# A tokenizing convolution computed as three half-length sub-convolutions

**Profile.** One profiled execution on the slowest core, in us unless ns is written; L12 is line 12 of the kernel. 1 busy time (PEld: TensorE's weight loads), 2 busy tenths in 40 slices (PEclk: granted clock), 3 DMA queues, 4 the chain that ended last, 5 costly groups with the idle time before them and its releaser, 6 DMA issues.

```text
span 642.8 us, 13827 instructions
## 1 busy us (share of the span) xinstructions
PE 468.4 (73%) x5100; PEld 294.6 (46%) x5100; DVE 396.4 (62%) x1522; ACT 304.0 (47%) x656; POOL 167.1 (26%) x239
## 2 busy tenths in 40 slices
PE   4799999999997436888888888888877666555200
PEld 2344444444442124566666666665655535445200
DVE  4753554554544413699998889999998633744420
ACT  0123323323223136688888778888886562211000
POOL 2000000000000000003333333333333352777773
PEclk9899999999997557899998889999999656955555
DMA  4051121121200000001111111111000017211000
GB/s 157 16 187 42 41 82 42 47 76 42 69 13 0 2 25 10 14 7 42 41 42 35 35 35 35 35 36 34 25 24 23 21 33 230 95 39 34 23 18 1
DMA packets 26435, 29.06 MB, mean 45 GB/s; under 512 B 5255, under 2 KB 20853, under 8 KB 26112
## 3 DMA queue, kind: packets, MB, share of 16 engines
q1 hardware_dynamic: 21584, 23.32, 11.9%
q0 software_dynamic: 4352, 4.47, 2.5%
q10 hardware_dynamic: 432, 0.38, 0.2%
HBM read 15.01 MB, written 17.69 MB: 51 GB/s over the span
## 4 chain that ended last, share of the span: by engine, by line
PE 47%; DVE 17%; ACT 13%; POOL 12%; issue 8%; DMA 2%; SPq 0%; DVEq 0%; POOLq 0%; ACTq 0%
POOL out L404 10%; PE pair L440 9%; PE pair L520 3%; ACT L784 3%; ACT L779 3%; PE pair L529 3%; PE pair L601 3%; PE pair L454 3%; DVE state L991 3%; PE pair L511 2%; PE pair L464 2%; PE pair L557 2%; PE pair L458 2%; PE pair L468 2%; PE pair L480 2%
## 5 line engine op out<-in xcount | busy, mean ns | idle before, releaser
L440 PE MATMUL pair<-xin,wconv 128*128 128x470 f32 x256 | 114.2, 571 | 8.6 <-DMA ssm_out<-in_ssm_out 8.6
L440 PEld LDWEIGHTS pair<-xin,wconv 128*128 128x128 f32 x256 | 49.8, 195 | 63.1 <-issue 54.6
L391 POOL DMA_INDIRECT slots<-pay,slot x64 | 68.9, 1076 | 23.0 <-issue 14.6
L372 POOL TENSOR_SCALAR pay<-cst 128x4 int32<-128x4 f32 x16 | 4.6, 290 | 270.0 <-DVE pay L1143 269.1
L404 POOL DMA_INDIRECT out<-res,u x56 | 54.6, 976 | 28.9 <-issue 16.8
L520 PEld LDWEIGHTS pair<-qs,k 128*32 128x32 f32 x2560 | 30.9, 114 | 59.9 <-DVE near L1085 48.4
L520 PE MATMUL pair<-qs,k 128*32 128x32 f32 x2560 | 40.3, 201 | 23.5 <-DVE near L1085 23.4
L557 PE MATMUL pair<-u,wqkav 128*128 128x470 f32 x96 | 49.5, 601 | 3.2 <-ACT q L790 3.2
L978 DVE TENSOR_TENSOR u<-pair,rstd 128x470 f32<-128x470 f32 x16 | 10.4, 648 | 60.3 <-ACT rstd L728 60.3
L683 PE MATMUL pair<-wexp_c,ut 128*128 128x128 f32 x128 | 24.6, 353 | 26.9 <-DVE res L1236 26.2
L376 POOL TENSOR_SCALAR r_over<-r_rank 128x4 f32<-128x4 f32 x16 | 7.8, 488 | 137.0 <-DVE r_rank L1130 137.0
(11 more groups left out here) (228 smaller groups left out, 1115.3 us busy)
## 6 DMA issues: line engine op xcount, KB each, us to landing
slots<-empty SPq DMA_DIRECT2D x12, 393.0 KB, 3.6
xin<-in_x SPq DMA_DIRECT2D x15, 249.0 KB, 2.9
u<-slots SPq DMA_DIRECT2D x14, 262.0 KB, 4.1
wsel<-in_we SPq DMA_DIRECT2D x32, 64.0 KB, 2.7
out<-plain SPq DMA_DIRECT2D x16, 128.0 KB
out<-plain SPq DMA_DIRECT2D x16, 107.0 KB
wexp<-in_wexp SPq DMA_DIRECT2D x1, 1024.0 KB, 5.0
bexp<-in_bexp SPq DMA_DIRECT2D x1, 1024.0 KB, 7.1
```

The lines of the kernel that those rows point to most:

```text
L391: pool.indirect_dma_start(out=slots, out_offset=bass.IndirectOffsetOnAxis(ap=slot[zp][:, m:m + 1], axis=0), in_=pay[zp][:, m, :], in_offse ...
L440: mm = pe.matmul(psH[par][:, 0:W], wconv[:, j, :], xin[par][:, :, 2 * j:2 * j + L], start=(j == 0), stop=(j == TAPS - 1))
```

**Starting point.**

| what | value |
|---|---|
| median of 3 runs | 639.82 us (639.6 to 641.34) |
| profiled execution | 644.57 us, span 642.8 us |
| TensorE busy, whole span | 468.4 us (73%) |
| VectorE, ScalarE, GpSimd busy | 396.4, 304.0, 167.1 us |
| convolution passes (line 440) | 256, 114.2 us busy |
| one pass of 470 columns, full clock | 0.56 us from its start to its end |
| one pass of 235 columns (line 511) | 0.36 us, 0.73 us at most |
| VectorE at 126 to 130.5 us: vin, u2, scan, h, state, D term, sum of u2 | 0.65, 0.64, 1.13, 0.62, 0.64, 0.70, 0.64 us |
| ScalarE, an activation of 470 columns | 0.56 to 0.65 us |

**Task.**

```python
PATCH_SIZES = [4, 8, 16]
min_len = seq_len - max(PATCH_SIZES) + 1          # 235
embs = []
for p, W, b in zip(PATCH_SIZES, Ws, bs):
    idx = jnp.arange(min_len)[:, None] + jnp.arange(p)[None, :]
    win = x[:, idx, :]
    Wk = W.reshape(-1, p, d)
    embs.append(jnp.einsum('blpd,hpd->blh', win, Wk) + b)
out = jnp.stack(embs, axis=1).mean(axis=1)
return out + pos[:, :min_len, :]
```

**Change tried.** Position t = 2m + s of a sequence is now kept as phase s and index m. With even and odd taps of the weights, the convolution is three sub-convolutions of four products each: D uses the difference of odd and even weights on the odd phase, A uses the even weights on the sum of both phases, O the odd weights on the sum of the odd phase and the next even one. Even outputs are A + D, odd outputs are O - D. The two sums of x are made on GpSimd, the difference of weights once on VectorE, and VectorE places D with the position embedding first and adds A or O to it later. The order of work on TensorE and VectorE is changed with it; the two norms now share one PSUM bank for their variances, and the units overlap by one more step.

```diff
@@ -39,7 +39,9 @@
 U = B // BU
 NTOK = B * L
 TAPS = PATCH // 2
-XT = S_IN - 1
+XT = S_IN // 2 - 1
+LE = (L + 1) // 2
+LO = L // 2
 N_STATE = 64
 E = 16
...
         h = sb("h", [P, U * NT * P])
         u2 = sb("u2", [P, NTOK])
-        xin = [sb(f"xin{i}", [P, BU, XT]) for i in range(2)]
+        xin = [sb(f"xin{i}", [P, BU, 2, XT]) for i in range(2)]
...
@@ -190,9 +192,13 @@
         rest_ut = [sb(f"rest_ut{i}", [P, 2, P]) for i in range(2)]
         rest_res = [sb(f"rest_res{i}", [P, P]) for i in range(2)]
 
+        sums = [t[:, 0:2 * BU * XT].rearrange("p (s b t) -> p s b t", s=2, b=BU) for t in qs]
+        wdiff = plain[0]
+        pos_c = [ffn[:, 0:BU * LE].rearrange("p (b t) -> p b t", b=BU),
+                 ffn[:, BU * LE:W].rearrange("p (b t) -> p b t", b=BU)]
+
         pair = [pb(f"pair{i}", 2) for i in range(4)]
-        psH0, psC, psV, psB, psY, psC2, psV2, psH1 = [p[:, i, :] for p in pair for i in range(2)]
-        psH = [psH0, psH1]
+        psA, psC, psV, psB, psY, psC2, psD, psO = [p[:, i, :] for p in pair for i in range(2)]
         bk = [p[:, i, :] for p in pair for i in range(2)]
         near_ps, far_ps = pair[1], pair[2]
...
@@ -268,7 +274,8 @@
             def load_x(k, par):
                 u = 2 * k + par
                 need(sp, "conv_done", u - 1)
-                sp.dma_start(xin[par][:, :, :], ins["x2"][:, bass.ds(u * BU, BU), :]).then_inc(s[f"x{par}"], 16)
+                need(sp, "sums_ready", u - 1)
+                sp.dma_start(xin[par][:, :, :, :], ins["x2"][:, bass.ds(u * BU, BU), :, :]).then_inc(s[f"x{par}"], 16)
 
             def prefill(c):
                 sp.dma_start(slots.rearrange("(p c m) r -> p c m r", p=P, c=FILLS)[:, bass.ds(c, 1), :, :]
...
@@ -362,6 +369,15 @@
             for t in rest_res:
                 pool.memset(t[:, :], 0.0).then_inc(s["pads_ready"], 1)
             pool.wait_ge(s["pads_ready"], PADS)
+
+            for u in range(U):
+                xe, xo = xin[u % 2][:, :, 0, :], xin[u % 2][:, :, 1, :]
+                own = sums[u % 2]
+                pool.wait_ge(s[f"x{u % 2}"], 16 * (u // 2 + 1))
+                need(pool, "conv_done", u - 1)
+                pool.tensor_tensor(own[:, 0, :, :], xe, xo, ALU.add)
+                pool.tensor_tensor(own[:, 1, :, 0:XT - 1], xo[:, :, 0:XT - 1], xe[:, :, 1:XT], ALU.add)\
+                    .then_inc(s["sums_ready"], 1)
 
...
@@ -435,19 +451,32 @@
                 else:
                     pe.wait_ge(s[f"x{par}"], (u - par) * 8 + 16)
 
-            def conv(u, par, a, b):
+            def conv_d(u, par):
+                for j in range(TAPS // 2):
+                    mm = pe.matmul(psD[:, 0:BU * LE].rearrange("p (b t) -> p b t", b=BU), wdiff[:, j, :],
+                                   xin[par][:, :, 1, 2 * j:2 * j + LE], start=(j == 0), stop=(j == TAPS // 2 - 1))
+                mm.then_inc(s["conv_d"], 1)
+
+            def conv_a(par, a, b):
                 for j in range(a, b):
-                    mm = pe.matmul(psH[par][:, 0:W], wconv[:, j, :], xin[par][:, :, 2 * j:2 * j + L],
-                                   start=(j == 0), stop=(j == TAPS - 1))
-                if b == TAPS:
+                    mm = pe.matmul(psA[:, 0:BU * LE].rearrange("p (b t) -> p b t", b=BU), wconv[:, 2 * j, :],
+                                   sums[par][:, 0, :, 2 * j:2 * j + LE], start=(j == 0), stop=(j == TAPS // 2 - 1))
+                if b == TAPS // 2:
+                    mm.then_inc(s["conv_a"], 1)
+
+            def conv_o(par, a, b):
+                for j in range(a, b):
+                    mm = pe.matmul(psO[:, 0:BU * LO].rearrange("p (b t) -> p b t", b=BU), wconv[:, 2 * j + 1, :],
+                                   sums[par][:, 1, :, 2 * j:2 * j + LO], start=(j == 0), stop=(j == TAPS // 2 - 1))
+                if b == TAPS // 2:
                     mm.then_inc(s["conv_done"], 1)
 
             def body(u, par):
                 v, y = u - 1, u - 2
                 if live(u):
                     x_wait(u, par)
-                    need(pe, "h0", u - 1)
-                    conv(u, par, 0, 2)
+                    need(pe, "pos_read", u)
+                    conv_d(u, par)
                 if live(v):
                     need(pe, "h0", v + 1)
                     need(pe, "u1_ready", v)
@@ -457,33 +486,36 @@
                     need(pe, "h1", y)
                     pe.matmul(psY[:, 0:W], ssm_out[:, :], state[:, :], start=True, stop=True).then_inc(s["y1"], 1)
                 if live(u):
-                    conv(u, par, 2, 4)
+                    need(pe, "sums_ready", u + 1)
+                    conv_a(par, 0, 2)
                 if live(y):
                     need(pe, "h1", y + 1)
                     need(pe, "u2_ready", y)
                     pe.matmul(psC2[:, 0:W], const("center"), seg(h, y), start=True, stop=True).then_inc(s["cen2"], 1)
                 if live(v):
                     need(pe, "sq1", v + 1)
-                    need(pe, "std1", v)
+                    need(pe, "std2_ready", v - 1)
                     pe.matmul(psV[:, 0:W], const("mean"), sq[:, :], start=True, stop=True).then_inc(s["var1"], 1)
                 if live(u):
-                    conv(u, par, 4, 6)
+                    conv_a(par, 2, 4)
+                    conv_o(par, 0, 1)
                 if live(y):
                     need(pe, "sq2_ready", y + 1)
-                    need(pe, "std2_ready", y)
-                    pe.matmul(psV2[:, 0:W], const("mean"), sq2[:, :], start=True, stop=True).then_inc(s["var2"], 1)
-                if live(u):
-                    conv(u, par, 6, 7)
+                    if live(v):
+                        need(pe, "std1", v + 1)
+                    pe.matmul(psV[:, 0:W], const("mean"), sq2[:, :], start=True, stop=True).then_inc(s["var2"], 1)
+                if live(u):
+                    conv_o(par, 1, 3)
                 if live(v):
                     need(pe, "u1_ready", v + 1)
                     need(pe, "vin_ready", v)
                     pe.matmul(psB[:, 0:W], ssm_in[:, :], u1[:, :], start=True, stop=True).then_inc(s["bu"], 1)
                 if live(u):
-                    conv(u, par, 7, 8)
+                    conv_o(par, 3, 4)
 
             pe.wait_ge(s["cst_in"], 16)
             pe.wait_ge(s["ssm_in_dma"], 32)
-            units(pe, body, 2)
+            units(pe, body, 3)
 
 
             gps = bk[0]
...
+                    act.activation(std2[:, :], psV[:, 0:W], ACT.Ln, bias=eps[:, :]).then_inc(s["std2_ready"], 1)
                     need(act, "std2_ready", y + 1)
                     need(act, "u2_ready", y)
                     act.activation(rstd2[:, :], std2[:, :], ACT.Exp, scale=-0.5).then_inc(s["rstd2_ready"], 1)
 
...
@@ -869,11 +901,31 @@
             def over_batches(ap):
                 return ap.rearrange("p (a t) -> p a t", a=1).to_broadcast([P, BU, L])
 
-            def residual(u, par):
-
+            def both(ps, n):
+                return ps[:, 0:BU * n].rearrange("p (b t) -> p b t", b=BU)
+
+            def over_pair(ap, n):
+                return ap.rearrange("p (a t) -> p a t", a=1).to_broadcast([P, BU, n])
+
+            def place(u):
+
+                need(dve, "conv_d", u + 1)
+                need(dve, "h0", u)
+                dve.scalar_tensor_tensor(pos_c[0], both(psD, LE), 1.0 / 3.0, over_pair(posb[:, 0:LE], LE),
+                                         ALU.mult, ALU.add)
+                dve.scalar_tensor_tensor(pos_c[1], both(psD, LE)[:, :, 0:LO], -1.0 / 3.0, over_pair(posb[:, LE:L], LO),
+                                         ALU.mult, ALU.add).then_inc(s["pos_read"], 1)
+
+            def even(u):
+                need(dve, "conv_a", u + 1)
+                need(dve, "pos_read", u + 1)
+                dve.scalar_tensor_tensor(two(seg(h, u))[:, :, 0:L:2], both(psA, LE), 1.0 / 3.0, pos_c[0],
+                                         ALU.mult, ALU.add)
+
+            def odd(u):
                 need(dve, "conv_done", u + 1)
-                dve.scalar_tensor_tensor(two(seg(h, u)), two(psH[par][:, 0:W]), 1.0 / 3.0, over_batches(posb[:, :]),
-                                     ALU.mult, ALU.add).then_inc(s["h0"], 1)
+                dve.scalar_tensor_tensor(two(seg(h, u))[:, :, 1:L:2], both(psO, LO), 1.0 / 3.0, pos_c[1],
+                                         ALU.mult, ALU.add).then_inc(s["h0"], 1)
 
             steps = [0]
...
@@ -889,8 +941,10 @@
             n1 = TAPS // 2 * P
             wc = wconv[:, :, :].rearrange("p j h -> p (j h)")
             then(dve.tensor_tensor(wc[:, 0:n1], wc[:, 0:n1], wconv1[:, :, :].rearrange("p j h -> p (j h)"), ALU.add))
-            dve.tensor_tensor(wc[:, 0:n1 // 2], wc[:, 0:n1 // 2], wconv0[:, :, :].rearrange("p j h -> p (j h)"),
-                              ALU.add).then_inc(s["conv_w"], 1)
+            then(dve.tensor_tensor(wc[:, 0:n1 // 2], wc[:, 0:n1 // 2], wconv0[:, :, :].rearrange("p j h -> p (j h)"),
+                                   ALU.add))
```

(58 more changed lines are left out.)

**Estimate beforehand.** TensorE was taken to set the pace between 30 and 200 us. From 640 us, fourteen units save 22.5 us, the start adds 2.5 and the end saves 1: 619 us, range 611 to 630.

**Effect.** The kernel now needs 3.1% less time.

The kernel after takes 620.84 us (620.5 to 621.23, four runs) against 640.48 us (639.6 to 641.34) for the kernel before: 0.969 of the time, 95% interval 0.967 to 0.971, or 19.6 us less.

The account below looks back on a forecast made before the run.

Parts of the forecast that it names:

- Columns set the price of a pass, and the loads hide: TensorE convolution: 24 short passes at about 0.198 us each, 0.19 us weight loads just hidden; 4.75 us per unit for 6.3.
- A period of 10.2 us: One unit (two batches) on TensorE: new period about 10.2 us instead of 11.82, 1.6 us less, for fourteen units.
- The wait of 0.45 us ahead of the output product of the state space: TensorE, each unit: scan and state come later, so this product waits about 0.45 us for VectorE.
- the wait for h: TensorE, each unit: the 0.50 us wait for h from VectorE goes, since h is now written before the scan.
- What was worth what: Per unit: convolution columns save 1.55 us; the 0.50 us wait for h goes, a wait of about 0.45 us comes.
- GpSimd has room: Sums on GpSimd: perhaps 1.2 us per unit, with a whole unit of time to run in.
- Start: First h on VectorE delayed 1.6 us by weight difference and four small operations; less unit 1 work ahead; about +2.5 us.
- End: Last unit: the last h is ready before the scan, giving about 1 us back.

**Why the prediction was right.**

The forecast was 619 us (611 to 630), and 620.84 us was measured. The main cause of the gain is that each unit of the first stage (two batches; 16 units in all) streams 5,648 columns instead of 7,520 through TensorE, which sets the pace there: 9.5 us of passes instead of 11.0. The period of a unit fell by as much, from 11.82 to 10.26 us, because the new order of work kept the waits from growing. With the passes of the new kernel stretched back to the old number of columns, all else as it is, the period was 11.07 us and the kernel took 634.2 us, 13.4 of the 19.6 us. With the columns alone cut in the old kernel the period was 10.70 us.

**Columns set the price of a pass, and the loads hide: right.** The forecast said 0.198 us per short pass and 4.75 us of convolution per unit; the passes came every 0.195 to 0.200 us. With 14 more passes and loads per unit for the same columns, the old kernel's period moved from 11.82 to 11.84 us, and its time (642.5 us against 641.21) did not change.

**A period of 10.2 us: right, 10.26.** The wait of 0.45 us ahead of the output product of the state space that the forecast named was there, at the forecast size if it is read from the starts of the products. Read in the same way, the wait for h that it replaced was 0.68 us and not 0.50. A new wait of 0.10 us ahead of the second centering, which the forecast did not have, and 0.10 us more for the slower first pass behind it make that up.

**What was worth what: the step that failed.** The forecast put 1.55 us of the period down to the columns, and let the two waits (0.50 us gone, 0.45 us new) nearly cancel, as if each were a cost of its own. Four kernels, with the old or the new order of work and with many or few columns, show that the waits depend on the columns, and that both waits end one chain of work on VectorE:

| period of a unit | 7,520 columns | about 5,650 columns |
|---|---|---|
| old order | 11.82 us | 10.70 us |
| new order | 11.07 us | 10.26 us |
| TensorE's passes alone | 11.0 us | 9.5 us |

In the old order the fewer columns are worth 1.12 us, not 1.57, and the wait for h grows from 0.50 to 0.96 us. With the old columns the new order alone is worth 0.75 us, as no wait is left. Together they bring 1.56 us, less than the sum: given the new order the columns are worth 0.81 us, and given the fewer columns the order 0.44. So there is no single split of the gain. The forecast needed old and new waits to be nearly equal. They were (about 0.8 us per unit in both kernels, the slower first passes counted in), but the old wait was longer than the forecast had it, and the new kernel has 0.2 us beside the wait that was forecast; that the two errors cancel is luck. The link is the stretch from the input product to the output product of the state space, which VectorE's chain sets: 4.72 us in the old order whatever the columns, 4.02 us in the new kernel. (With the new order and the old columns it is 4.22 us, which TensorE's own passes fill.) In the old order, what was saved inside the stretch (0.45 us) came back as waiting, and what was saved outside of it (1.12 us) shortened the period. When the second norm was put between the input of the scan and the scan, this stretch grew to 4.27 us, and the period by the same 0.26 us. Moving only the write of h ahead of the scan in the old kernel shifted the wait from one product to the next (0.50 us to 0.41 us) and gave 0.09 us per unit and no measurable time (639.72 us). So the new order's worth is taken to lie in the whole rearrangement: a shorter write of h ahead of the scan (0.39 us instead of 0.62), the second norm begun while the input product runs, the centering no longer tied to the write behind the scan. Which of these weighs how much was not taken apart beyond the two single moves.

**GpSimd has room: right in the steady units.** The forecast had the two sums of x at 1.2 us per unit; they take 1.3 to 1.5. With them left out from the third unit on, the period stayed at 10.26 us and the time at 621.02 us. At the start they cost VectorE about 1.1 us, which the forecast put at nothing.

**Start: right in sign, its first step mis-sized.** The forecast had the first h 1.6 us later and 2.5 us lost in all. VectorE finished the first h at 26.23 us instead of 23.50, 2.7 us later:

```profile
22.85 0.65 DVE L875 SCALAR_TENSOR_TENSOR h<-pair,posb 128x470 f32<-128x470 f32 x1
```

```profile
25.84 0.39 DVE L927 SCALAR_TENSOR_TENSOR h<-pair,ffn 128x234 f32<-128x234 f32 x1
```

About 1.1 us of that are operations of VectorE that took longer while a sum ran on GpSimd (the last section has them). Yet the first output product of the state space came at 37.18 us instead of 35.17, only 2.0 us later. Without the sums of the third unit and later ones, the first h was there 0.9 us earlier (25.29 us) and the output product came no earlier (37.23 us), as TensorE worked longer at half clock: it took 3.48 us over the first eight passes behind the wait instead of 3.24, and 1.73 us over the centering instead of 0.95. Two variants of the old kernel had their first output product at 35.9 and 36.3 us, so part of the 2.0 us may be spread between runs.

**End: not settled.** The forecast had 1 us back. From the output product of the last unit but one to the choice of experts, the kernel after takes 19.05 us, and the old kernel 19.74 us with the write of h moved and 19.63 us with its products halved, 0.6 us more. But the new kernel without most of its sums, which has the same work there, took 19.93 us, so these runs don't show a gain at the end.

Fourteen periods gave 21.85 us. With 2.0 us lost at the start and at most 0.6 back at the end this makes 19.9 to 20.5 us at the end of the stage, against 19.6 us in the medians; the stages behind took 416.4 to 420.4 us in the profiled runs of all kernels, so the rest lies inside that spread.

**What to carry to other kernels.**

Where streaming columns set TensorE's pace, fewer columns in more and shorter passes can pay. Compare a pass with the load of its weights first: here they were nearly equal at about 235 float32 columns (0.20 and 0.19 us), and the loads stayed hidden; what shorter passes would do was not measured. Before crediting a saving in full, find the stretch of the period that another engine's chain sets (here 4.72 of 11.82 us): a saving inside that stretch can come back as a wait (here 0.45 of 1.57 us in the old order of work, and about 0.75 in the new one). A wait taken away alone proves little; look at whether the next product waits for the same chain.

**What the runs showed of the hardware.**

The clock at the end of the stage differs between runs of nearly the same code. In the profiled run of before, TensorE was busy for 0.21 us of the 2 us up to 200 us, at full clock, and then worked through the next products at half clock (1.2 GHz where 2.4 is full speed); windows of it (times, then PE, PEld, DVE, ACT, POOL busy, clock, DMA):

```profile
200.00:204.00 4.00, 3.26 (x6) 1.23 (x6) 2.10 (x4) 0.56 (x1) 0.00 (x0) 0.63 0.00 0
204.00:208.00 4.00, 3.86 (x5) 1.03 (x4) 0.36 (x1) 1.92 (x4) 0.00 (x0) 0.51 0.00 0
```

The old kernel with its products halved, which has the same order and columns, was busy for 1.14 us of the 2 us up to 200 us and kept the full clock in the same place:

```profile
200.00:204.00 4.00, 2.05 (x5) 0.88 (x6) 3.53 (x6) 0.56 (x1) 0.00 (x0) 1.00 0.00 0
204.00:208.00 4.00, 2.87 (x7) 1.07 (x7) 0.65 (x1) 2.82 (x5) 0.00 (x0) 1.00 0.00 0
```

The last two output products of the state space stood 11.74 us apart in the first and 9.66 us in the second. So 2.1 us of the difference between the two profiled runs come from the clock at this place. Whether the change has a part in that is open: of the four profiled kernels in the old order two had it (11.74 us, and 12.14 with fewer columns) and two did not (9.66 and 9.77); of the four in the new order none had it (9.77 to 9.97).

While a sum ran on GpSimd, a VectorE operation on one element per partition with two inputs in SBUF took 0.40 us instead of 0.16, and one on 512 elements 0.80 instead of 0.69. Beside the sums of the third unit an operation on eight elements with one tensor input took 0.69 us instead of 0.22, and one with two took 0.48 instead of 0.23. These four are the 1.1 us at the start. Timelines of VectorE and GpSimd in the kernel after:

```profile
6.37 0.61 POOL L379 TENSOR_TENSOR qs<-xin 128x246 f32<-128x246 f32 x1
...
6.73 0.80 DVE L943 TENSOR_TENSOR wconv<-wconv 128x512 f32<-128x512 f32 x1 [5.87 <-DMA wconv<-in_wconv]
...
9.25 0.71 POOL L378 TENSOR_TENSOR qs<-xin 128x248 f32<-128x248 f32 x1 [2.27 <-DMA xin<-in_x]
...
9.57 0.40 DVE L958 TENSOR_TENSOR tab<-tab,cols 128x1 f32<-128x1 f32 x1
...
19.57 0.71 POOL L378 TENSOR_TENSOR qs<-xin 128x248 f32<-128x248 f32 x1 [9.03 <-DMA xin<-in_x]
19.61 0.69 DVE L998 TENSOR_SCALAR tmpn<-cosn,tab 128x8 f32<-128x8 f32 x1
...
20.23 0.62 POOL L379 TENSOR_TENSOR qs<-xin 128x246 f32<-128x246 f32 x1
20.40 0.48 DVE L1000 SCALAR_TENSOR_TENSOR cosn<-cosn,tab,tmpn 128x8 f32<-128x8 f32 x1
```

The Trainium skill, page "GPSIMD Engine Reference", section "Specifications", says that GpSimd shares its SBUF interfaces with VectorE and contends with instructions that have two SBUF inputs; the rows with two such inputs agree. In the steady units it cost nothing that can be measured: the operations that ran beside the sums there (the D term, h1, and the placing of D) took 0.70, 0.65 and 0.40 us with and without the sums. The last two read one input from PSUM. The D term has two inputs in SBUF, and beside it the sum gave way instead: a sum of 248 columns took 0.70 us by itself, a median of 0.78 in the kernel after, where it ran beside the last 0.3 us or less of the D term, and 1.06 where the two ran together for 0.5 us, in the new kernel with the input of the scan ahead of the second norm.
